# Six dense groups in place of five, with the second propagation's table kept on chip

## The diff under test

The first two propagations gather 236 tiles each (59 quads in place of 63), and build six dense groups: four of 25 tiles with a window of 224 destinations, two of 28 tiles with 256. The third propagation stays at 336 gathered tiles and two groups for each of two relations. Four dense matrices, not three, are stored and loaded again. The first propagation's sums are no longer multiplied by W1: the product W1 W2 is made once, and multiplies the second propagation's sums. The plain sums are transposed to rows, and stay on chip in the buffer that held x, as the second propagation's dense table; they are stored in HBM for the gathers too. x is loaded a second time into the buffer of the first table. The sixth group's second product begins two slots ahead of the second propagation's first quad. One-hots of the gathered tiles are still made tile by tile; the one for the unit is made in the same function. Clears of a dense matrix wait for fifths of a product. At the end of the first propagation three chunks are turned ahead of the last quad, and one behind it. The order of two steps behind the second propagation's last quad changes.

```diff
-PASS_QUADS = (63, 63, 84)
-FIRST_BUILT = 252
+PASS_QUADS = (59, 59, 84)
+FIRST_BUILT = 236
...
+GROUP_TILES = (SMALL, SMALL, SMALL, SMALL, LARGE, LARGE)
+GROUP_WINDOW = (224, 224, 224, 224, 256, 256)
...
+BUILDS = (Building(0, 1, 8, 0, None, 0), Building(0, 9, 9, 1, None, 1), Building(0, 18, 9, 2, None, 0),
+          Building(0, 27, 9, 3, None, 1), Building(0, 36, 9, 4, None, 0), Building(0, 45, 8, 5, None, 1),
...
+PRODUCTS = (Product(0, 9, 9, 0, 0), Product(0, 18, 9, 1, 1), Product(0, 27, 9, 0, 2), Product(0, 36, 9, 1, 3),
+            Product(0, 45, 8, 0, 4), Product(0, 53, 6, 1, 5),
+            Product(1, -2, 6, 1, 5), Product(1, 4, 9, 0, 4), Product(1, 13, 9, 1, 3), Product(1, 22, 9, 0, 2),
+            Product(1, 31, 9, 1, 1), Product(1, 40, 8, 0, 0),
...
+STARTS[0].update({20: 15, 28: 16, 40: 17, 44: 18, 48: 19, 56: 20, 57: 21, 59: 22, 60: 23, 61: 24, 62: 14})
+STARTS[1].update({4: 24, 16: 23, 20: 22, 24: 21, 28: 20, 32: 19, 40: 18, 44: 17, 48: 16, 52: 15, 61: 14})
...
-                load_mid()
+                load_nodes()
+                load_part(8, (0, PIECES))
...
-            def apply_mid(n, c, bank, copied_rows):
...
+            def join_weights():
+
                 pe.wait_ge(rel_bias_ready, 1)
                 for k in range(K):
-                    last = nc.tensor.matmul(bank[0:rows_of(c), 0:D], acc[:, k, c * P:c * P + rows_of(c)],
-                                            w_prop[0][:, k, :], start=(k == 0), stop=(k == K - 1))
+                    for i in range(K):
+                        last = nc.tensor.transpose(ps_b[0][:, k * D + i * P:k * D + (i + 1) * P],
+                                                   w_prop[0][:, i, k * P:(k + 1) * P], identity[:, :])
+                last.then_inc(weights_turned, 1)
+                pe.wait_ge(weights_copied, 1)
+                for i in range(K):
+                    for k in range(K):
+                        last = nc.tensor.matmul(ps_c[0][:, i * D:(i + 1) * D], gate_i[0][:, k, i * P:(i + 1) * P],
+                                                w_prop[1][:, k, :], start=(k == 0), stop=(k == K - 1))
+                last.then_inc(weights_joined, 1)
+
+            def turn_mid(n, c):
+
+                pe.wait_ge(both_ready, 1)
+                if n >= 3:
+                    pe.wait_ge(rows_ready, n - 2)
+                m = rows_of(c)
+                for k in range(K):
+                    last = nc.tensor.transpose(mid_bank(n)[0:m, k * P:(k + 1) * P], acc[:, k, c * P:c * P + m],
+                                               identity[:, :])
                 last.then_inc(dense_done, 1)
...
+                        k, i = divmod(m, CHUNKS)
+                        c, table_rows = (ORDER[0][i] if n == FIRST_SECOND else i), (back if own.prop == 0 else front)
+                        w = window_of(own.build)
+                        if n == FIRST_SECOND and k == 0:
+                            pe.wait_ge(rows_ready, i + 1)
+                        last = nc.tensor.matmul(dense_ps[:, k * WINDOW:k * WINDOW + w],
+                                                table_rows[:, c, k * P:(k + 1) * P], parts[own.place][:, c, 0:w],
+                                                start=(i == 0), stop=(i == CHUNKS - 1))
+                        if k == K - 1 and i % PIECE == PIECE - 1:
+                            last.then_inc(piece_applied, 1)
...
                     for q in range(PASS_QUADS[p]):
+                        if p == 0 and q == PASS_QUADS[0] - 1:
+                            group_steps(p, q)
+                            chunk_first(p, q)
+                            for n in range(later, later + AHEAD_CHUNKS):
+                                complete(0, ORDER[0][n])
+                                turn_mid(n, ORDER[0][n])
+                            multiply_quad(p, q)
+                            sum_unit(p, q // 2)
+                            break
```

More of the change, by code:

```diff
@@ L44 @@
 PAD_REL = REL
-PASS_QUADS = (63, 63, 84)
-FIRST_BUILT = 252
+PASS_QUADS = (59, 59, 84)
+FIRST_BUILT = 236
 BUILT = COLS - FIRST_BUILT
-GROUP = 28
-GROUPS_BUILT = BUILT // GROUP
+SMALL, LARGE = 25, 28
+GROUP_TILES = (SMALL, SMALL, SMALL, SMALL, LARGE, LARGE)
+GROUP_WINDOW = (224, 224, 224, 224, 256, 256)
+GROUPS_BUILT = len(GROUP_TILES)
+SMALL_GROUPS = 4
+FIRST_LARGE = FIRST_BUILT + SMALL_GROUPS * SMALL
+THIRD_BUILT = COLS - FIRST_LARGE
 WINDOW = 256
@@ L91 @@
 UNITS = COLS // BLOCK
[L95 to L99, removed]
+BOTH = (14, 14, 21)
+STARTS = ({4 * c + 6: c for c in range(14)}, {4 * c + 6: c for c in range(14)}, {4 * c + 10: c for c in range(0, 18, 2)})
+STARTS[0].update({20: 15, 28: 16, 40: 17, 44: 18, 48: 19, 56: 20, 57: 21, 59: 22, 60: 23, 61: 24, 62: 14})
+STARTS[1].update({4: 24, 16: 23, 20: 22, 24: 21, 28: 20, 32: 19, 40: 18, 44: 17, 48: 16, 52: 15, 61: 14})
 STARTS[2].update({70: 22, 78: 18, 82: 19, 88: 20})
@@ L153, in build @@
         kept_parts = nc.dram_tensor("kept_parts", (len(KEPT), P, CHUNKS * WINDOW), F32, kind="Internal").ap()
-        nodes = sb("nodes", [P, CHUNKS * D])
+        front = sb("front", [P, CHUNKS, D])
+        back = sb("back", [P, CHUNKS, D])
         acc = sb("acc", [P, K, NODES + WINDOW])
-        hid = sb("hid", [P, CHUNKS, D])
         row_f = sb("row_f", [P, CHUNKS * NARROW])
@@ L283, in build @@
         hidden_stored = [sem(f"hidden_stored{g}") for g in range(GROUPS)]
-        mid_stored = [sem(f"mid_stored{v}") for v in range(REL)]
-        late_stored, messages_stored = sem("late_stored"), sem("messages_stored")
+        mid_stored, messages_stored = sem("mid_stored"), sem("messages_stored")
+        nodes_in = [sem(f"nodes_in{g}") for g in range(GROUPS)]
         part_stored = [sem(f"part_stored{i}") for i in range(len(KEPT))]
         part_loaded = {n: sem(f"part_loaded{n}") for n in LOADS}
-        mid_loaded = sem("mid_loaded")
         messages_loaded = [sem(f"messages_loaded{r}") for r in range(REL)]
@@ L332, in chunk_nodes @@
         def chunk_nodes(c):
-            return nodes[:, c * D:(c + 1) * D]
+            return back[:, c, :]
         def pair(ps):
@@ L403, in pair_nodes @@
         def pair_nodes(c):
-            return nodes[:, :].rearrange("p (c f) -> p c f", f=D)[:, pair_span(c), :]
+            return back[:, pair_span(c), :]
         def pair_sums(c, k):
@@ L441, in uses_before, with building, first_tile, window_of @@
                         if product.place == own.place and product.build < u and product.prop <= own.prop), default=0)
-        def bank_copied(n):
-            return n if n <= LATE else max(n - 2, LATE)
         def built_by(u):
-            return (u + 1) * GROUP
+            return sum(GROUP_TILES[own.group] for own in BUILDS[:u + 1])
+        def building(j):
+            u = next(u for u in range(len(BUILDS)) if j < built_by(u))
+            return u, j - built_by(u - 1) if u > 0 else j
+        def first_tile(g):
+            return FIRST_BUILT + sum(GROUP_TILES[:g])
+        def window_of(u):
+            return GROUP_WINDOW[BUILDS[u].group]
         def rows_copied(p):
@@ L470, in _ @@
                     sp.wait_ge(group_scaled, sum(SHARES[:g + 1]))
-                sp.dma_start(table[0].rearrange("(c p) f -> p c f", p=P)[:, a:b, :], hid[:, a:b, :])\
+                sp.dma_start(table[0].rearrange("(c p) f -> p c f", p=P)[:, a:b, :], back[:, a:b, :])\
                     .then_inc(hidden_stored[g], 16)
@@ L481, in store_mid, with load_nodes @@
                 sp.wait_ge(rows_ready, n + 1)
[L482 to L487, removed]
+                sp.dma_start(table[1][c * P:c * P + rows_of(c), :], front[0:rows_of(c), c, :]).then_inc(mid_stored, 16)
+            def load_nodes(by_parts=True):
+                if by_parts:
+                    sp.wait_ge(piece_applied, PIECES * FIRST_SECOND)
+                for g in (GROUPS - 1, *range(GROUPS - 1)):
+                    sp.dma_start(back[:, g * GC:(g + 1) * GC, :],
+                                 x.rearrange("(c p) f -> p c f", p=P)[:, g * GC:(g + 1) * GC, :])\
+                        .then_inc(nodes_in[g], 16)
             def keep_part(u):
@@ L491, in keep_part @@
                 i = KEPT.index(u)
[L492 to L503, removed]
+                w = window_of(u)
+                sp.dma_start(kept_parts[i, :, 0:CHUNKS * w].rearrange("p (c n) -> p c n", n=w),
+                             parts[BUILDS[u].place][:, :, 0:w]).then_inc(part_stored[i], 16)
             def load_part(n, pieces):
@@ L520, in load_messages @@
             def load_messages(r):
-                sp.wait_ge(group_applied, FIRST_THIRD + PARTS * r)
+                sp.wait_ge(piece_applied, PIECES * (FIRST_THIRD + PARTS * r))
                 a, last = r * N_NODES, CHUNKS - 1
-                sp.dma_start(hid[:, 0:last, :], table[2][a:a + last * P, :].rearrange("(c p) f -> p c f", p=P))\
+                sp.dma_start(front[:, 0:last, :], table[2][a:a + last * P, :].rearrange("(c p) f -> p c f", p=P))\
                     .then_inc(messages_loaded[r], 16)
```

(89 more changed lines are left out.)

193 lines of the change are left out of this document (89 added, 104 removed).

## The computation

```python
h = relu(layernorm(x))
h = segment_sum((h @ W1)[src] * weight, dst)      # first propagation
x = x + segment_sum((h @ W2)[src] * weight, dst)  # second propagation
h = relu(layernorm(x))
S = h[src]
msgs = where(rel == r, relu(relu(S @ Wr.T + br) @ Wr.T + br))  # r = 0, 1
agg = segment_sum(msgs, dst)                       # third propagation
# one LSTM step on agg (gates i, g, o), then a three-layer MLP
x = x + mlp(lstm(agg))
```

## Where the time went without the edit

| | before |
|---|---|
| median of 3 runs | 1175.21 us (1168.54 to 1177.21) |
| the profiled execution | 1165.71 us, span 1164.0 us |
| TensorE busy | 935.3 us (80%) |
| GpSimd busy | 812.6 us (70%) |
| VectorE busy | 588.9 us (51%) |
| ScalarE busy | 260.1 us (22%) |
| gathers issued by GpSimd | 252 + 252 + 336 |

### One profiled run, no edit

The page is one execution under the profiler, slowest core; times in us unless marked ns, Lnnn a source line. Parts: engine busy times, 40 slices in busy tenths (PEclk is TensorE's granted clock), DMA queues, the critical chain, the costliest instruction groups (busy, mean ns, idle before and its releaser), DMA issues.

```text
span 1164.0 us, 16331 instructions
## 1 busy us (share of the span) xinstructions
PE 935.3 (80%) x5312; PEld 669.9 (58%) x5312; DVE 588.9 (51%) x2196; ACT 260.1 (22%) x598; POOL 812.6 (70%) x858
## 2 busy tenths in 40 slices
PE   0567979999994699899999886788797669987776
PEld 0235756666662477677777654365565447665444
DVE  7675766676622233334333446866266636423332
ACT  4310020212011112223334362011310301111213
POOL 3777777777773777776666763777777777777771
PEclk9988999999997699999999899999999979999789
DMA  8536364644344344755643444333333463333341
GB/s 274 165 110 221 113 219 123 227 118 114 109 119 160 106 115 115 239 160 194 222 116 117 127 121 161 118 105 109 106 114 113 132 195 110 116 105 114 113 123 54
DMA packets 74383, 162.74 MB, mean 140 GB/s; under 512 B 15863, under 2 KB 44598, under 8 KB 73783
## 3 DMA queue, kind: packets, MB, share of 16 engines
q0 software_dynamic: 40320, 110.15, 32.4%
q1 hardware_dynamic: 33975, 51.49, 12.8%
HBM read 135.67 MB, written 25.91 MB: 139 GB/s over the span
## 4 chain that ended last, share of the span: by engine, by line
PE 56%; issue 9%; DVE 7%; ACT 3%; DMA 1%; DVEq 1%; SPq 0%; ACTq 0%
PE dense_ps L1637 21%; PE quad_ps L1403 7%; PE build_ps L1608 6%; PE window_ps L1416 3%; DVE sel L851 2%; PE ps_a L1496 2%; PE ps_c L1480 2%; PE ps_a L1446 2%; PE ps_c L1496 2%; PE ps_a L1480 2%; PE ps_c L1469 1%; PE ps_b L1496 1%; PE ps_b L1469 1%; PE ps_a L1506 1%; DMA part<-kept_parts 1%
## 5 line engine op out<-in xcount | busy, mean ns | idle before, releaser
L639 POOL DMA_INDIRECT rows<-table_messages,msg_idx x336 | 323.3, 962 | 124.9 <-issue 101.2
L1637 PE MATMUL dense_ps<-part,hid 128*128 128x256 f32 x1400 | 342.7, 391 | 17.0 <-issue 7.1
L639 POOL DMA_INDIRECT rows<-table_mid,src_idx x252 | 238.5, 946 | 107.3 <-issue 70.0
L1637 PEld LDWEIGHTS dense_ps<-part,hid 128*128 128x128 f32 x1400 | 269.4, 196 | 74.0 <-issue 27.6
L639 POOL DMA_INDIRECT rows<-table_hidden,src_idx x252 | 241.5, 958 | 90.5 <-issue 88.3
L1403 PE MATMUL quad_ps<-rows,sel 128*32 128x256 f32 x1680 | 143.2, 411 | 127.6 <-issue 106.0
L872 DVE TENSOR_TENSOR acc<-window_ps,acc 128x192 f32 x106 | 37.4, 353 | 343.1 <-PE window_ps L1416 336.9
L1009 DVE TENSOR_TENSOR part<-build_ps,part 128x300 f32 x252 | 117.1, 465 | 166.1 <-PE build_ps L1608 159.4
L1608 PE MATMUL build_ps<-keyed,lo_hot 128*128 128x300 f32 x504 | 177.7, 457 | 13.1 <-DVE part L1009 10.2
L1403 PEld LDWEIGHTS quad_ps<-rows,sel 128*32 128x32 f32 x1680 | 36.4, 110 | 184.5 <-issue 164.5
L1159 ACT ACTIVATE spread_rows<-quad_ps 128x256 f32<-128x256 f32 x106 | 40.7, 384 | 441.7 <-PE quad_ps L1403 422.0
(11 more groups left out here) (204 smaller groups left out, 844.7 us busy)
## 6 DMA issues: line engine op xcount, KB each, us to landing
kept_parts<-part SPq DMA_DIRECT2D x3, 3200.0 KB, 11.6
part<-kept_parts SPq DMA_DIRECT2D x15, 640.0 KB, 6.6
hid<-table_messages SPq DMA_DIRECT2D x2, 3072.0 KB
table_messages<-out_rows SPq DMA_DIRECT2D x23, 256.0 KB
rows<-table_messages,msg_idx POOLq DMA_INDIRECT x336
rows<-table_hidden,src_idx POOLq DMA_INDIRECT x252
rows<-table_mid,src_idx POOLq DMA_INDIRECT x252
nodes<-x SPq DMA_DIRECT2D x5, 640.0 KB, 7.6
```

The source lines that it names most:

```text
L639: pool.indirect_dma_start(rows[:, slot, s, :], None, table[p][:, :], bass.IndirectOffsetOnAxis(ap=index, axis=0))\
L1637: last = nc.tensor.matmul(dense_ps[:, k * WINDOW:(k + 1) * WINDOW], hid[:, c, k * P:(k + 1) * P], parts[own.place][:, c, :], start=(c == 0 ...
```

## Forecast, written ahead of the run

GpSimd's gathers were taken to pace the first two propagations as long as TensorE keeps up. Gains of 17 + 5 + 18 = 40 us, less about 4, gave 36 us and a forecast of 1139 us, range 1122 to 1159.

## Measured

The kernel now needs 2.8% less time.

| | before | after |
|---|---|---|
| median, compared side by side | 1173.64 us (1168.54 to 1177.21) | 1138.02 us (1135.24 to 1140.38) |
| ratio, 95% interval | | 0.9724 (0.9695 to 0.9754) |
| span of the profiled execution | 1164.0 us | 1136.4 us |
| TensorE busy in the span | 935.3 us | 938.7 us |
| GpSimd busy in the span | 812.6 us | 782.6 us |

By this ratio the kernel is 2.8% faster (the two medians lie 3.0% apart). The profiled execution of before is faster than its median (1165.71 us), so the two traces show 27.6 us, less than the medians do.

A forecast was written before the change was run, and what follows sets the result against it.

The forecast's parts named there:

- the 36 us: Whole kernel: the forecast gain, 17 + 5 + 18 = 40 us less about 4, giving 1139 us.
- A gather costs 1.25 us, and 16 fewer give 20 us a propagation if TensorE follows: First two propagations: a gather takes 0.95 us and 0.30 us of issue; sixteen fewer in each remove 40 us together.
- TensorE's work in the first propagation stays equal and fits: First propagation: 12 and 11 us more, 18 less; work about equal in 20 us less, tight but fitting, counted as 17.
- 12 more were forecast: First propagation: 300 products in place of 250, 128 us in place of 116 on TensorE.
- 11 more: First propagation: sixteen builds more at 0.705 us each add 11 us.
- the step that put the last dense products ahead of the last gather: Handover after the first propagation: only one chunk, not five, follows the last gather; about 5 us off GpSimd's 16.70 us wait.
- The transposes in place of the products with W1: First propagation: each of 25 chunks gets two transposes (0.41 us) instead of products (1.13 us), 18 us less TensorE work.
- The second propagation gives 18 us: Second propagation: 15 us where TensorE sets the pace, and relation work starting earlier; 18 in all.
- the hole between the propagations: Handover before the second propagation, where GpSimd waited 16.70 us: the second propagation's added group runs there.
- the narrower products: Products of 224 columns estimated at 0.406 us against 0.464 at 256; the second propagation's other five groups cost 104, not 116.
- relation work starting earlier: Second propagation: relation work starts earlier, which brings its 15 us gain to 18 in all.
- Four us for the joined weights and x read again: Whole kernel: a loss of about 4 us for the joined weights, the table's switch and x read again.

## Looking back

### Why the prediction got the time right and one of its steps wrong

The prediction was 1139 us, and the median is 1138.02 us. That they agree this closely is partly luck. For the first propagation and the handover behind it 22 us were forecast (17 and 5), and the traces show 9.9; for the second 18 were forecast, and they show 21.7. Together that is 31.6 us in place of 40. The rest lies in the starting point: the 36 us were taken off a median of 1175.21 us, while the profiled execution of the kernel before took 1165.71 us, and later rounds gave that kernel 1169.28 and 1168.70 us.

**The main cause.** The gain has two parts of similar size: fewer gathers shorten the first propagation, and TensorE's idle time at the head of the second propagation is put to use. The kernel before with 32 gathers fewer (16 in each of the two propagations), and nothing else changed, gained 13.0 us (1169.28 to 1156.28). The kernel after with 32 spare gathers put in, so with everything else changed, gained 14.5 us (1154.79). Together these are 27.5 us; the whole change, taken from the same 1169.28 us, gives 31.3. The fewer gathers alone made the first propagation 11.0 us shorter. The second, which gained most (350.8 to 329.1 us), gained by TensorE's idle time: its work there is the same, 300.9 and 301.3 us, but its idle time fell from 49.9 to 27.9 us, most of it at the head, because the sixth group's products and the first chunk run there. They multiply a table that never left the chip, and began at 352.27 us, 2.7 us before the first gather that had to wait until that table was stored; whether a table read back from HBM would have given as much was not tried. With those products put back between the later quads, and six chunks begun later with them, the second propagation took 346.0 us and the kernel 1152.85 us.

**A gather costs 1.25 us, and 16 fewer give 20 us a propagation if TensorE follows.** The price was right; the condition held only in part. In the first propagation the stretch of the gathers fell from 318.0 to 300.0 us. In the second it fell from 329.0 to 303.0 us, but 16 fewer gathers alone made that propagation only 2.2 us shorter, and 16 spare ones in the kernel after only 6.1 us longer, so it was not mainly the gathers that set its length.

**TensorE's work in the first propagation stays equal and fits, which gives 17 us, and 5 more come off the handover.** The prices were near: the products went from 119.9 to 129.2 us (12 more were forecast), the builds from 96.4 to 105.9 (11 more). The gathers' stretch, too, became shorter as forecast, by 18.0 us. What failed is the step that put the last dense products ahead of the last gather and took 5 us off GpSimd's wait of 16.7 us. That wait rose by 8.1 us to 24.8, so the first propagation with it gained 9.9 us, not 22. The prediction priced the work as an average over the propagation, but it is uneven. Over the eight quads from 45 to 52 of 59, where the fifth group's products and the sixth group's builds share the slots, TensorE took 5.9 us a quad and the gathers 5.1, and its lag (from the end of a quad's last gather to the start of its products) grew from 8.9 us at quad 45 to 15.3 at quad 53, counting from 0. There the last group's products begin. Before, they were spread over ten quads, five to each; a quad took TensorE 3.7 us, and a lag of 11.0 us was worked off to 1.9. After, 50 products at 0.464 us each stand in six quads: 8.3 products (3.9 us), a quad's own products (0.64 us), half a unit (0.29 us) and at times a chunk (0.44 us) are about 5 us, against 5.0 us of gathers, so the lag stayed. TensorE began the last quad's product 19.2 us behind the last gather, where before it was 1.9 us. The reordering itself did what was forecast, and more: from the last quad's product to the next gather it takes 5.7 us in place of 14.8. With 40 of those 50 products left out the wait was 8.7 us and the kernel 17.7 us faster, so TensorE's backlog is what cost the time there.

**The transposes in place of the products with W1, 18 us of TensorE work.** Put back, the products cost 11.7 us, all in the first propagation. That is as large as the gain there; they paid for the added group.

**The second propagation gives 18 us.** It gave 21.7. The mechanisms named were the right ones, the hole between the propagations for the added group and the narrower products. Narrower products are worth about what was estimated, 0.058 us each: with 256 columns again in 200 of them TensorE had 11.3 us more work and the kernel took 11.8 us more. The part that was put down to relation work starting earlier, about 3 us, no run shows by itself.

**Four us for the joined weights and x read again.** No run shows them as a loss. Joining the weights made TensorE late early in the first propagation (a lag of 9.0 us at quad 1, 2.7 in the kernel with the products with W1 back, which does not join them), but by quad 8 the lag was 2.7 us again. The third propagation and the end took 3.6 us more in the trace after than in the trace before, but that program is unchanged, and the end behind the last gather alone has 3.7 us of it, at a lower clock (shown below).

The Trainium skill, Perfetto Trace Analysis, in Optimization Strategy, says that the most contended engine may change over time and that performance may then be improved "by interleaving those regimes". These runs agree: the gathers set the pace in the first propagation until its end, TensorE in the second, and products moved by some slots, with the chunks that wait for them, were worth 14.8 us.

### What to carry to other kernels

Where two engines are close to each other in load, price the work for each stretch, not as an average over a stage: 40 products cost 17.7 us in six crowded slots at the end of one propagation, while the kernel before had TensorE waiting some 24 us at the head of the next. To see such a backlog grow, compare the end of each quad's gathers with the start of its products, quad by quad: in the first propagation it reached 15 us while GpSimd waited for a free place on chip for 2.5 us in all. Look first for the places at which the busiest engine idles at a handover between stages, and for work whose inputs are already on chip to put there. To split a change with two suspected causes, make each of them alone, and compare by stage: here one cause acted in one stage and the other in the next.

### What the runs showed of the hardware

TensorE's granted clock followed its idle time at the head of the second propagation. Windows of the kernel before, then of the kernel after, at the head (the granted clock is third from the end):

```profile
364.00:400.00 36.00, 15.68 (x80) 8.92 (x81) 5.27 (x25) 1.15 (x3) 27.07 (x29) 0.55 0.56 173
```

```profile
355.00:400.00 45.00, 38.08 (x206) 28.77 (x205) 13.39 (x58) 3.73 (x11) 34.04 (x37) 0.92 0.77 235
```

With TensorE idle for more than half of the stretch a quad's products took 1.08 us, at 1.2 GHz (the granted clock is 0.50 from 374 to 388 us); with the sixth group's products ahead only the first quad did, and the next took 0.64 us, at 2.4 GHz (1.00 from 371 to 377 us). The Trainium skill, TensorE: Matmul & The Clock Gate, in Part 1, says that the clock is halved when TensorE has been idle and full when it has been busy; the trace agrees.

The same showed where it was not looked for. The end of the kernel, behind the last gather, is the same program before and after, but took 22.4 us before and 26.1 us after. In the windows of that end, before and then after, the granted clock is 1.00 and 0.83: in the kernel after, a phase at the lower clock fell nearer to the end. In the eight traces of this document the end took from 22.4 us, at 0.95 or 1.00, to 27.6 us, at 0.75, so some us of a difference between two kernels can come from there.

```profile
1141.60:1164.00 22.40, 15.45 (x88) 11.69 (x88) 5.06 (x12) 7.94 (x22) 0.00 (x1) 1.00 0.11 36
```

```profile
1110.30:1136.40 26.10, 18.92 (x90) 13.31 (x90) 5.05 (x12) 8.46 (x23) 0.00 (x0) 0.83 0.10 31
```
